# A twelfth resident tile slot in place of the second weight copy and half of the interpolation table

### What is the reference?

```python
def _L0_conv_ref(x, w_qkv, temperature, w_proj, bn_gamma, bn_beta):   # b=16, c=1024, h=w=64
    xr = x.reshape(b, c, 16, 4, 16, 4).mean(axis=(3, 5))
    qkv = jnp.einsum('bchw,oc->bohw', xr, w_qkv)
    q, k, v = (to_heads(t) for t in jnp.split(qkv, 3, axis=1))        # 8 heads, 256 positions, 32 wide
    attn = jax.nn.softmax(jnp.einsum('bhld,bhmd->bhlm', _l2norm(q), _l2norm(k)) * temperature, axis=-1)
    out = jnp.einsum('bhlm,bhmd->bhld', attn, v).transpose(0, 1, 3, 2).reshape(b, 256, 16, 16)
    out = jax.image.resize(out, (b, 256, 64, 64), method='bilinear')
    out = jnp.einsum('bchw,oc->bohw', out, w_proj)
    mean, var = out.mean(axis=(0, 2, 3), keepdims=True), out.var(axis=(0, 2, 3), keepdims=True)
    return (out - mean) * rsqrt(var + 1e-5) * bn_gamma + bn_beta

x = x + _L0_conv_ref(_gn(x), ...)      # _gn: group norm, 32 groups of channels
```

### Which lines change?

`wp_n` is gone. The rows of the weights are made for each channel tile by two transposes of `wp_t` into bank 5 (`weight_rows`), copied by ScalarE into `w_row`, which lies in the constants that are no longer needed (`copy_rows`), and VectorE sums against that. The interpolation table `up` has 32 rows, not 64, for four distinct blocks of 8 rows (`UP_OF`); the windows of low rows start at 0, 4 and 8. The room goes to a twelfth slot, in which the buffers `a_t`, `a_c`, `g_sb` and some small ones lie until the attention has ended; `low` has three sets of its own. One tile more is loaded before the last stage (`LATE[5]`, after the last covariance product and the last transposes back), and one fewer in it.

```diff
@@ -50,7 +50,7 @@
 LAST_CHUNKS = ((0, 4), (4, 6), (6, 8))
 
 
-STREAM, SLOTS = 6, 11
+STREAM, SLOTS = 6, 12
 
 VALUES_FIRST = (0, TILES - 1)
 COUNTED = TILES - 1
@@ -66,13 +66,16 @@
 SLOT_OF += SLOT_OF[:len(ORDER) - SLOTS]
 
 
-RELOADS_AFTER = {0: (0,), 2: (1, 2), 4: (3, 4)}
+RELOADS_AFTER = {0: (0,), 2: (1, 2), 4: (3,)}
 UNIT = 1024
 UNITS = PIX // UNIT
 
-WINDOWS = (0, 5, 8)
-WINDOW_OF = (0, 0, 0, 1, 1, 1, 2, 2)
+WINDOWS = (0, 4, 8)
+WINDOW_OF = (0, 0, 0, 1, 1, 2, 2, 2)
+
+UP_OF, UP_BLOCKS = (0, 1, 2, 1, 2, 1, 2, 3), (0, 1, 2, 7)
 PARTS = 3
+UP_ROWS = 8 * len(UP_BLOCKS)
 
 
 def bilinear():
@@ -96,14 +99,15 @@
     gram = np.kron(u.T @ u, u.T @ u) / (B * PIX)
     gram = gram.reshape(LC, P, POS).transpose(1, 0, 2).reshape(P, LC * POS)
     rows = np.zeros((P, H))
-    for r in range(H):
-        rows[:, r] = u[r, WINDOWS[WINDOW_OF[r // 8]] + p // LOW]
+    for k, blk in enumerate(UP_BLOCKS):
+        for r in range(8):
+            rows[:, 8 * k + r] = u[8 * blk + r, WINDOWS[WINDOW_OF[blk]] + p // LOW]
     cols = u[:, p % LOW].T
     ones = np.full((P, P), 1.0 / POS)
     return np.concatenate([ident, group, gram, rows, cols, ones], axis=1).astype(np.float32)
 
 
-def program(nc, items, w_qkv_t, w_proj, w_proj_t, consts, out):
+def program(nc, items, w_qkv_t, w_proj_t, consts, out):
     item_rows = [x.rearrange("c h w -> c (h w)") for x in items]
     out_rows = [out[i].rearrange("c h w -> c (h w)") for i in range(OWN)]
 
@@ -134,23 +138,28 @@
         e_t_flat = late[:, 18944:19968]
         e_t = e_t_flat.rearrange("p (h m l) -> p h m l", h=2, m=LC)
 
+        a_t = late[:, 20480:20992].rearrange("p (l n) -> p l n", l=LC)
+        a_c = late[:, 20992:21504].rearrange("p (l n) -> p l n", l=LC)
+        g_sb = late[:, 21504:22024].rearrange("p (l n) -> p l n", l=LC)
+        gs = late[:, 22024:22104].rearrange("p (k t) -> p k t", t=TILES)
+        norm2 = late[:, 22104:22136].rearrange("p (l g) -> p l g", l=LC)
+        rnorm = late[:, 22136:22168].rearrange("p (l g) -> p l g", l=LC)
+        row_sum = late[:, 22168:22200].rearrange("p (a l g) -> p a l g", a=2, l=LC)
+
         con = sb("con", [P, C_ALL])
 
         q_last, k_last = (qk_sq[:, i, :].rearrange("p (c n) -> p c n", c=CC) for i in range(2))
         ident, group = con[:, C_IDENT:C_GROUP], con[:, C_GROUP:C_GRAM]
         gram = con[:, C_GRAM:C_ROWS].rearrange("p (l n) -> p l n", l=LC)
-        rows_f, cols_f = con[:, C_ROWS:C_COLS], con[:, C_COLS:C_ONES]
+        rows_f, cols_f = con[:, C_ROWS:C_ROWS + UP_ROWS], con[:, C_COLS:C_ONES]
         ones = con[:, C_ONES:C_END]
 
         centre_row = con[:, C_ROWS:C_END]
         temp = con[:, C_TEMP:C_GAMMA]
         gam, bet = con[:, C_GAMMA:C_BETA], con[:, C_BETA:C_ALL]
-        wp_n = sb("wp_n", [P, TILES, TD])
         wp_t = sb("wp_t", [P, CC, CH])
-        up = sb("up", [P, H, W], BF16)
+        up = sb("up", [P, UP_ROWS, W], BF16)
         att = sb("att", [P, OWN, CC, POS])
-        a_t = sb("a_t", [P, LC, TD])
-        a_c = sb("a_c", [P, LC, TD])
 
 
         EXTRA = 2
@@ -159,42 +168,34 @@
         cov_rows = (cov[:, HALF:HALF + TD + EXTRA], cov[:, 0:HALF])
         mixed_block = slice(2 * HALF, 2 * HALF + P)
 
-        g_sb = sb("g_sb", [P, LC, CC * HALF])
         g_blocks = g_sb[:, :, :].rearrange("p l (k n) -> p l k n", n=HALF)
         o_sb = sb("o_sb", [P, CC, POS])
 
 
         low32 = o_sb[:, :, :].rearrange("p c n -> p (c n)")[:, 0:3 * P]
-        low_rest = con[:, 0:3 * P]
-        low = sb("low", [P, 2, PARTS, 3 * P], BF16)
-        half = 3 * P // 2
-        a_t_flat = a_t[:, :, :].rearrange("p l n -> p (l n)")
-        low_late = [a_t_flat[:, 0:half].bitcast(BF16), a_t_flat[:, half:2 * half].bitcast(BF16),
-                    con[:, 2 * half:3 * half].bitcast(BF16)]
+        w_row = con[:, C_ROWS - TD:C_ROWS]
+        low_rest = con[:, C_GROUP:C_GROUP + 3 * P]
+        low = sb("low", [P, 3, PARTS, 3 * P], BF16)
 
         def low_parts(i):
 
-            return low_late if i % 3 == 2 else [low[:, i % 3, part, :] for part in range(PARTS)]
+            return [low[:, i % 3, part, :] for part in range(PARTS)]
 
 
         first = sb("first", [P, TILES])
         sums = sb("sums", [P, TILES])
         sumsq = sb("sumsq", [P, 2, TILES])
-        gs = sb("gs", [P, 10, TILES])
         mean_c, off_first, var_c, dev, neg_mean, dev_sq, var_eps, rstd, scale_c, shift_c = \
             (gs[:, i, :] for i in range(10))
         minus_half = sb("minus_half", [P, TILES])
-        norm2 = sb("norm2", [P, LC, 2 * HEADS])
-        rnorm = sb("rnorm", [P, LC, 2 * HEADS])
         neg_max = sb("neg_max", [P, 2, 2 * LC])
-        row_sum = sb("row_sum", [P, 2, LC, HEADS])
         row_inv = sb("row_inv", [P, LC, HEADS])
         table_load = sb("table_load", [P, 1])
         bn = sb("bn", [P, 7, TILES])
         bn_second, bn_offset, bn_mean, bn_var, bn_rstd, bn_scale, bn_shift = (bn[:, i, :] for i in range(7))
 
         bn_cols = sumsq[:, :, :].rearrange("p k t -> p (k t)").rearrange("p (t e) -> p t e", e=EXTRA)
-        bn_junk = a_c
+        bn_junk = centre_row
         ps = ctx.enter_context(nc.psum_tensor("ps", [P, 8, 512], F32))
 
         def bank(n, k=1):
@@ -209,7 +210,7 @@
         x_landed = [sem(f"x_landed{s}") for s in range(SLOTS)]
         stored = [sem(f"stored{s}") for s in range(SLOTS)]
         w_landed, con_landed = sem("w_landed"), sem("con_landed")
-        wp_t_landed, wp_n_landed = sem("wp_t_landed"), sem("wp_n_landed")
+        wp_t_landed = sem("wp_t_landed")
         set_up, up_ready = sem("set_up"), sem("up_ready")
         paired, pooled_done, squared = sem("paired"), sem("pooled_done"), sem("squared")
         sums_ready, mean_ready, group_mean = sem("sums_ready"), sem("mean_ready"), sem("group_mean")
@@ -226,6 +227,7 @@
         gram_done, gram_copied = sem("gram_done"), sem("gram_copied")
         cov_done, cov_added = sem("cov_done"), sem("cov_added")
         at_turned, att_copied = sem("at_turned"), sem("att_copied")
+        w_turned, w_copied = sem("w_turned"), sem("w_copied")
         bn_product, bn_read, bn_ready = sem("bn_product"), sem("bn_read"), sem("bn_ready")
         bn_var_ready, bn_rstd_ready = sem("bn_var_ready"), sem("bn_rstd_ready")
         low_done, low_copied, split = sem("low_done"), sem("low_copied"), sem("split")
@@ -296,7 +298,6 @@
                 for t in range(3 if b == 0 else 0, TILES):
                     load(b, t)
             sp.dma_start(wp_t[:, :, :], w_proj_t.rearrange("(c p) n -> p c n", p=P)).then_inc(wp_t_landed, 16)
-            sp.dma_start(wp_n[:, :, :], w_proj.rearrange("(o p) n -> p o n", p=P)).then_inc(wp_n_landed, 16)
 
             def reload(i):
                 own, t = ORDER[i]
@@ -315,6 +316,9 @@
             reload(LATE[3])
             sp.wait_ge(mixed, B * ROUNDS)
             reload(LATE[4])
+            sp.wait_ge(cov_done, B)
+            sp.wait_ge(at_turned, OWN)
+            reload(LATE[5])
 
             def store_units(i):
                 own, t = ORDER[i]
@@ -351,8 +355,8 @@
             pool.memset(cov[:, :], 0.0).then_inc(set_up, 1)
             pool.wait_ge(con_landed, 16)
 
-            pool.tensor_tensor(up[:, :, :], rows_f.unsqueeze(2).to_broadcast([P, H, W]),
-                               cols_f.unsqueeze(1).to_broadcast([P, H, W]), ALU.mult)\
+            pool.tensor_tensor(up[:, :, :], rows_f.unsqueeze(2).to_broadcast([P, UP_ROWS, W]),
+                               cols_f.unsqueeze(1).to_broadcast([P, UP_ROWS, W]), ALU.mult)\
                 .then_inc(up_ready, 1)
 
             def pair_rows(b, t):
@@ -591,13 +595,22 @@
                 act.activation(low_parts(i)[0], bank(6)[:, 0:3 * P], ACT.Copy)
                 act.activation(low32, bank(6)[:, 0:3 * P], ACT.Copy).then_inc(low_copied, 1)
 
+            def copy_rows(k, n):
+
+                act.wait_ge(w_turned, k + 1)
+                wait(act, bn_read, k)
+                act.activation(w_row, bank(n)[:, 0:TD], ACT.Copy).then_inc(w_copied, 1)
+
             low_copy(0)
+            copy_rows(0, 5)
             low_copy(1)
             for i in range(len(ORDER)):
                 k = i // 2
                 if i % 2 == 0:
                     act.wait_ge(bn_ready, k + 1)
                 for u in range(UNITS):
+                    if u == 1 and next_column(i) is not None:
+                        copy_rows(next_column(i), 5)
                     if u == 2 and i + 2 < len(ORDER):
                         low_copy(i + 2)
                     act.wait_ge(upsampled, i * UNITS + u + 1)
@@ -839,17 +852,17 @@
             centre(b)
             add_cov(b)
 
-            dve.wait_ge(wp_n_landed, 16)
 
             def bn_variance(k, n):
 
+                dve.wait_ge(w_copied, k + 1)
                 dve.wait_ge(bn_product, k + 1)
                 products = bank(n)[:, 0:TD + EXTRA]
                 dve.tensor_copy(bn_cols[:, k, :], products[:, P:HALF])
                 dve.tensor_tensor_reduce(
```

(21 more changed lines are left out.)

### What did one profiled run look like?

How to read it: one execution, slowest core, us unless ns; L and a number is a source line. 1 busy time by engine, 2 the same in 40 slices (tenths; PEclk the granted TensorE clock), 3 DMA queues, 4 the chain that set the end, 5 groups by cost and what they waited for, 6 DMA issues and landing times.

```text
span 1025.5 us, 11531 instructions; the slowest of 8 cores (1017.7 to 1025.5 us)
## 1 busy us (share of the span) xinstructions
PE 852.9 (83%) x3798; PEld 514.3 (50%) x3798; DVE 751.3 (73%) x839; ACT 776.2 (76%) x998; POOL 656.9 (64%) x651
## 2 busy tenths in 40 slices
PE   0055889999999999999899989898898899999970
PEld 0023456555555555555555555555555556655530
DVE  2255777887979888888878888788786756577770
ACT  3465786988979898989888979797977644477770
POOL 5477776777777968787868777777776610344320
PEclk9986788888888888888888888888886889999995
DMA  9999999999999999999999999999999526499999
GB/s 289 344 337 340 342 337 341 342 338 342 344 344 344 343 343 344 342 341 342 342 341 348 342 342 346 339 343 342 341 340 343 170 93 220 180 294 317 351 350 328
DMA packets 25596, 329.49 MB, mean 321 GB/s; under 512 B 2624, under 2 KB 3648, under 8 KB 6080
## 3 DMA queue, kind: packets, MB, share of 16 engines
q1 hardware_dynamic: 25536, 328.75, 93.8%
HBM read 295.19 MB, written 33.55 MB: 321 GB/s over the span
## 4 chain that ended last, share of the span: by engine, by line
DMA 32%; PE 25%; DVE 19%; POOL 9%; issue 8%; SPq 2%; POOLq 1%; ACT 1%; DVEq 0%
DMA slots<-item 32%; DVE slots L628 10%; POOL slots L367 8%; PE ps L1261 8%; DVE slots L690 3%; PE ps L996 3%; PE ps L969 3%; PE ps L917 3%; PE ps L984 2%; DVE neg_max L682 2%; PE ps L1223 2%; SPq L287 2%; PE ps L933 1%; PE ps L1233 1%; POOL slots L409 1%
## 5 line engine op out<-in xcount | busy, mean ns | idle before, releaser
L482 ACT ACTIVATE slots<-slots 128x4096 uint8<-128x4096 f32 x128 | 475.4, 3723 | 55.2 <-DMA slots<-item 55.1
L367 POOL TENSOR_TENSOR slots<-slots 128x2048 f32<-128x2048 f32 x95 | 430.1, 4534 | 79.3 <-DMA slots<-item 68.4
L628 DVE TENSOR_REDUCE slots<-slots 128x256 f32<-128x2048 f32 (+1 forms) x128 | 361.5, 2827 | 39.6 <-POOL slots L367 39.4
L917 PE MATMUL ps<-slots 128*128 128x512 f32 x512 | 265.7, 655 | 3.1 <-POOL slots L409 3.1
L933 PE MATMUL ps<-slots 128*128 128x256 f32 x512 | 151.7, 435 | 10.2 <-POOL slots L409 10.2
L510 ACT ACTIVATE slots<-ps,neg_max 128x256 f32<-128x256 f32 x256 | 118.1, 482 | 44.3 <-DVE neg_max L682 28.3
L917 PEld LDWEIGHTS ps<-slots 128*128 128x128 f32 x512 | 98.7, 208 | 94.6 <-issue 93.7
L933 PEld LDWEIGHTS ps<-slots 128*128 128x128 f32 x512 | 104.7, 214 | 61.2 <-issue 33.2
L682 DVE TENSOR_REDUCE neg_max<-ps 128x4 f32<-128x1024 f32 x64 | 78.0, 1219 | 47.0 <-PE ps L969 46.8
L996 PE MATMUL ps<-slots 128*32 128x256 f32 x512 | 77.9, 429 | 22.5 <-DVE slots L690 18.8
L886 DVE TENSOR_TENSOR slots<-slots,ps 128x1024 f32<-128x1024 f32 x64 | 77.9, 1219 | 21.7 <-ACT ps L604 19.0
(11 more groups left out here) (100 smaller groups left out, 926.4 us busy)
## 6 DMA issues: line engine op xcount, KB each, us to landing
slots<-item SPq DMA_DIRECT2D x138, 2048.0 KB, 25.2
out<-slots SPq DMA_DIRECT2D x14, 2048.0 KB, 28.0
out<-slots SPq DMA_DIRECT2D x8, 512.0 KB, 15.2
slots<-w_qkv_t SPq DMA_DIRECT2D x1, 3072.0 KB, 32.4
wp_t<-w_proj_t SPq DMA_DIRECT2D x1, 1024.0 KB, 18.8
wp_n<-w_proj SPq DMA_DIRECT2D x1, 1024.0 KB, 21.6
con<-tables SPq DMA_DIRECT2D x1, 524.0 KB, 4.2
```

The costliest lines, as they stand in the source:

```text
L367: pool.tensor_tensor(paired_rows[m % 2].rearrange("p (a r w) -> p a r w", r=2, w=W), rows[:, :, 0:2, :], rows[:, :, 2:4, :], ALU.add)\
L482: act.activation(junk[:, n % 2, :], slots[:, s, :], ACT.Square, bias=slots[:, s, 0:1], scale=-1.0, accum_out=sumsq[:, b % 2, t:t + 1]).the ...
L628: dve.tensor_reduce(dst, src, AX.XY, ALU.add).then_inc(pooled_done, 1)
L917: last = pe.matmul(bank(lc), lhsT=pooled[:, t, lc * P:(lc + 1) * P], rhs=w_t[:, t, 0:2 * TD], start=(t == 0), stop=(t == TILES - 1), skip_ ...
```

### How fast was the old version?

| | us |
|---|---|
| measured, median of 3 (lowest to highest) | 1025.96 (1025.71 to 1033.01) |
| profiled execution, its own time | 1027.29 |
| its span on the slowest core (all cores) | 1025.5 (1017.7 to 1025.5) |
| TensorE matmul busy in the span | 852.9 |
| VectorE / ScalarE / GpSimd busy | 751.3 / 776.2 / 656.9 |
| DMA, main queue | 328.75 MB, 93.8% of 16 engines' span |

### Faster or slower?

Faster: a run takes 0.6% less time than it did.

| | before | after |
|---|---|---|
| median of 10 runs each, us (lowest to highest) | 1027.8 (1024.39 to 1033.01) | 1021.6 (1019.22 to 1023.79) |
| ratio after / before, 95% interval | | 0.994 [0.9925, 0.9955] |
| profiled execution, its own time, us | 1027.29 | 1023.79 |
| its span on the slowest core (all cores), us | 1025.5 (1017.7 to 1025.5) | 1022.0 (1009.7 to 1022.0) |

What follows compares the result with a forecast made beforehand. The prediction took the kernel after the last batch item to be bound by its DMA queue. Its sum was 1026.0 - 5.9 - 0.5 = 1019.6 us; it forecast 1019.5 us, range 1014.5 to 1024.

Steps and rivals of the forecast that it cites:

- The main cause: Last stage: one 2 MB reload leaves the full DMA queue, 2.097 MB at 356 GB/s, so its drain ends 5.9 us earlier.
- the queue sets the end: After the last batch item: engines end by 997.1 us, span 1025.5 us, about 28 us of stores still queued.
- a load before the first store is free: About 881 us: DMA nearly idle, share 0.01 from 882 to 888 us, so 6 us of load fit beside first stores.
- the removed 1 MB weight load and half of the table product are worth nothing: Before the last stage: the second weight copy's load and half the table product set the end nowhere; no gain counted.
- TensorE's added work: Last stage: two 304 ns transposes per channel tile, 0.6 us each tile, 4.9 us in all, hidden behind the queue.
- The half microsecond for SyncE's wait: Last stage: fifth reload no longer makes SyncE wait for the store just issued; a microsecond at most, 0.5 us counted.
- The strongest rival in the prediction: Last stage: transposes, ScalarE copy, VectorE product stall TensorE over 3 us at eight tiles, 1037 us; slower by over 1%: 0.04.

### Why was the prediction right, and the step that was mis-sized?

The prediction was 1019.5 us from 1026.0 us, 6.5 us less (its own terms, 5.9 us for the load and 0.5 us for a wait, add up to 6.4 us). Measured were 6.2 us less (1027.8 to 1021.6 us, ratio 0.994 [0.9925, 0.9955]). The interval reaches from 4.6 to 7.7 us, so the close agreement is in part luck: the measurement does not tell 5.9 us from 6.5 us.

**The main cause.** The last stage is bound by its DMA queue, and the change moved one 2 MB load out of that full queue into a stretch in which the queue had been nearly idle. When the load alone was moved back behind the first output tile's store, everything else left as changed, the kernel took 0.9997 [0.9969, 1.0024] of the time before: the gain was gone whole, and the stage from the first store to the end was 6.0 us longer again (median of the cores 137.4 us against 131.4 us), with the last store issued 110.0 us behind the first in both, so it is the queue and not the engines that took longer. The prediction had 5.9 us, as 2.097 MB at the 356 GB/s of the queue while it drains.

**That the queue sets the end** was read from one stretch: at 1000 to 1010 us in the kernel before no engine worked and the DMA ran at a share of 1.01 and 356 GB/s. After the change the same stretch shows 0.99 and 349 GB/s, the last add ends at 999.7 us and the span at 1022.0 us. The 356 GB/s are those of one stretch of 10 us. From 904 to 1004 us the queue of the same core, before the change, was as full, at a lower mean rate (the last two columns are the DMA share and GB/s):

```profile
904.00:1004.00 100.00, 89.80 (x474) 49.30 (x472) 72.89 (x108) 73.53 (x77) 35.44 (x42) 0.97 1.01 337
```

At 337 GB/s the load would cost 6.2 us, at 356 GB/s 5.9 us, and the 6.0 us measured fit both. The Trainium skill, page "HBM Reference", section "Specifications (TRN2)", gives about 358 GB/s as one core's share when both cores of a pair stream. In the stretch from 1000 to 1010 us the eight cores of the kernel before moved 342 to 356 GB/s, which agrees with it; the mean over the 100 us is 6% lower.

**That a load before the first store is free** was read from a DMA share of 0.01 from 882 to 888 us and about a half in the next twelve. The measurement agrees: without that load at all, one output tile then lacking its input, the kernel took 0.9944 [0.9913, 0.9976] of the time before, no better than with it. The stage was 0.4 us shorter (131.0 us), less than the 2.4 us by which two executions with the same last stage differ (129.0 and 131.4 us). The interval leaves room for a cost of up to about 3 us; nothing shows one.

**That the removed 1 MB weight load and half of the table product are worth nothing** held too. With both put back the ratio was 0.9936 [0.9911, 0.996]. The copy landed at about 807 us and the queue then lay idle for 10 us, until a slot was free. In the kernel before, the full product ended at 12.0 us, ahead of GpSimd's first tile at 12.3 us. So 1 MB less traffic (295.19 to 294.14 MB read) is no part of the gain: what counts is the queue in the stage that it limits.

**The step that was mis-sized** is TensorE's added work. It was put at 0.6 us per channel tile and 4.9 us in all, from 304 ns for one transpose. The period of a channel tile grew from 14.27 to 14.45 us, 0.18 us, and the time from the first store to the last from 108.9 to 110.0 us, 1.1 us. Two errors lie in it. The 304 ns of the row used, and the 273 ns median of the new transposes, are one instruction from start to end, and such instructions overlap: two took 0.37 us together, and eight 1.03 us, so each further one costs 0.11 us. And the four products right behind them fell from 0.86 to 0.66 us in the chain; why, no run here isolates. Two transposes for 0.37 us less these 0.20 us make the 0.18 us within rounding. A like over-pricing was made when the transposes were multiplied by four: eight instead of two were put at 9 us over the stage, by 0.37 us for a pair, and the last store was issued 4.2 us later. The mis-sized step did no harm, since the engines' end is covered by the queue: with those 4.2 us added the stage took 131.3 us and the ratio was 0.9951 [0.9927, 0.9975], where 4.2 us passed on in full would have made 0.998. The Trainium skill, page "TensorE: Matmul & The Clock Gate", section "Part 4: PE-mode transpose", has about 275 ns for a 128x128 bf16 transpose in one kernel's context. The median here is 273 ns, for fp32. In this kernel that is the length of one, and one more costs 0.11 us.

**The half microsecond for SyncE's wait** was a term without a row: the fifth reload of the kernel before waited for the store issued just ahead of it, and the stores behind waited with it. No run shows a gain from its going. SyncE did come free earlier: the next store was issued 54.97 us behind the first instead of 59.64 us. But in the kernel before the queue had work all through that wait, which ended at 948 us (DMA share and GB/s stand last):

```profile
940.00:944.00 4.00, 4.00 (x20) 2.07 (x19) 2.51 (x3) 3.50 (x3) 2.55 (x3) 1.00 0.95 254
944.00:948.00 4.00, 4.00 (x26) 2.59 (x24) 3.30 (x9) 2.50 (x5) 1.31 (x2) 1.00 1.06 340
```

At DMA shares of 0.95 and 1.06 there was hardly a gap to win. The kernel with the load moved back has its five reloads behind stores and no wait for the fifth store, and its stage was not shorter than before the change (137.4 against 136.9 us). Half a microsecond is too small for these runs to settle.

**The strongest rival in the prediction**, a stall of 3 us and more at each channel tile by the new chain of transposes, ScalarE copy and VectorE product, does not show: TensorE's chain runs on with pieces of 0.14 us without work, and the last store is issued 22 us ahead of the end. Its 1037 us were not worked out either: eight stalls of 3 us would put the last add from 997.1 to 1021 us, and 5.9 us for one more tile of stores make about 1027 us. The distance of 22 us, 28 us before the change, less some 6 us for the last tile's own stores, is an estimate of what engine work may still grow by. Only a growth of 4.2 us was tried.

### What carries over to other kernels?

In a stage that a DMA queue bounds, price a transfer by where it stands: behind the stores this 2 MB load cost 6 us, in the gap before the first store it cost nothing measurable, and 1 MB of traffic outside the stage was worth nothing. Room in SBUF was worth here what it let start earlier, and it came from letting buffers that die at the stage's start share a tile slot. Price short transposes by the chain's pieces (us for so many), not by the length of one.

### What did the runs show that was not expected?

A further 128x128 fp32 transpose, back to back with others, cost 0.11 us at a granted clock of 1.00 (1.03 us for eight, 0.37 us for two), while the median length of one is 273 ns. The clock played no part: the granted clock was 1.00 in the stretches of the last stage in both kernels until TensorE ran out of work.
